# Graph layers on one core: edge scores made by one engine, and the edge rows of the index table loaded at other places

## The chip, the core and the metric

The kernel runs on one core of a Trainium2 chip. The core has five engines with queues of their own: TensorE (PE in the profile, its weight loads PEld), VectorE (DVE), ScalarE (ACT), GpSimd (POOL) and SyncE (SP), which here only issues transfers. They are ordered by semaphores. The metric is the device time of one execution in microseconds (us), lower is better.

## The reference

Eight layers follow one another on 625 nodes with 256 channels: four graph layers over the same 10,000 edges (src, dst, sorted by dst) and four expert or attention networks. The change lies in the first two and prepares the third. In short:

```
# layer 0, graph
f1  = edge_attr_54 @ w_f1a @ w_f1b;  g = edge_attr_256
m1  = f1 * g * xn[src];  m2 = m1 * g
agg = segment_sum(m1 | m2, dst)                  # 625 x 512
z0  = agg1 @ c1_wl + c1_bl + xn @ c1_wr          # layers 1 and 2
z1  = agg2 @ c2_wl + c2_bl + xn @ c2_wr
g0  = leaky(z0 @ lin1_w + b, 0.1); g1 = leaky(z1 @ lin2_w + b, 0.1)
x  += graph_norm([g0 | g1] @ cat_w + cat_b)
# layer 0, experts: mixture of the two best of 8, chosen by the mean node
# layer 1, graph: an edge score, softmax over the edges of each dst
score_e = edge_attr_128[e] . v  (+ node part of src, + constants)
```

`v` is the product of the edge weights and the attention vector, 128 numbers. Later layers need the 625 x 625 matrix `count` of how many edges lead from each node to each node.

## The kernel before

Nodes lie as 5 tiles of 125 partitions, edges as 80 columns of 125 partitions (ET = 80, TP = 125), worked on in 20 groups of four columns (NQ = 20).

`l0_gnn` has two blocks. The first (`l0e`) begins with the layer norm of x and small products, and then has two loops.

- *Counting loop* (about 25 to 80 us). For each group VectorE makes one-hot rows of dst in one of four buffers (`onehot16`, L418), ScalarE makes "ramps" of src (`steepen`, L353, four instructions of 625 columns each), and PE multiplies both into banks 0 to 6 (`tally`, L492). A tiny matmul (`mark`, L954) after each group frees the buffers; PE reads windows of node tiles, whose number depends on the data. Meanwhile POOL gathers the first node rows. At the end ScalarE copies the sums into `countT` and loads the weights `W`.
- *Edge loop* (80 to 227 us). SP loads the gates and features, POOL gathers xn[src], VectorE makes the messages `msg` and the one-hot rows `oh`, PE sums them into `agg`.

The second block (`l0m`, the dense part, 227 to 295 us) does the matrix products in five layers (`layers`, L572: c1, c2, lin1, lin2, cat), PE with five banks in turn, ScalarE copying each unit out. VectorE's order is written out by hand in L691 to L743: the places of dst and src within their tile and the split of src (L691 to L694); two subtractions that turn `countT` from sums into counts (L695 to L699); the copy of the turned places to 16 bit (L701), after which SP stores them to the DRAM table `end_rows`; small tables of spans (L703, L704); then copies of the turned count (`keep_count`), the scores and the two activations (L715). The last layer (cat) waits for both activations (`leaky`, L618). The subtraction uses the memory of `mask_s` as scratch.

The edge scores are made by two engines: POOL multiplies a quarter of the edge rows (20 columns of 128) by v in place (`weigh`, L662), and VectorE sums over the 128 (`scores`, L677). SP loads the four quarters one after another, the first ahead of the store of the places.

`l0_ffn` (295 to 380 us): as it begins, SP issues three broadcasts, each of one row of 10,000 16-bit numbers to all 125 partitions (20,000 bytes each): src, place of src and dst (`EdgeRows.load`, L2229). VectorE chooses two experts, POOL gathers their weights (1.05 MB each, L786), PE multiplies (L904, L913). VectorE makes `mask_s`, "is place number this partition", from the first broadcast (L873). `l1_gnn` uses the other two and `mask_s`.

## Time and profile before

| | us |
|---|---|
| median of 3 runs | 1029.44 (1025.28 to 1036.56) |
| profiled execution | 1030.9 |
| its span, first to last instruction | 1029.2 |
| mean granted TensorE clock | 0.793 |

| engine | busy us | share of the span |
|---|---|---|
| PE | 755.8 | 73% |
| DVE | 411.8 | 40% |
| POOL | 302.2 | 29% |
| ACT | 224.8 | 22% |

The profile is of one execution. An engine's busy time says little of what bounds a stretch; for that one reads which wait ends last there. In the timelines the first column is the start in us from the span's start, the second the duration from the first to the last of the merged instructions, then engine, line, operation, output tile, input tiles, shape and count; in brackets the idle time before and who ended it.

### The profile page before, as it was taken

To read this page: it belongs to the slowest core of one execution; us is meant where nothing else is said; L and a number is where in the kernel's file an instruction comes from. 1 tells how busy PE (TensorE), PEld (TensorE's weight loads), DVE (VectorE), ACT (ScalarE), POOL (GpSimd) and SP (SyncE) were. 2 spreads that over 40 slices of the span, in tenths; PEclk is the share of its full clock that TensorE was granted. 3 is DMA by queue.
4 is the path that set the end of the run, shared out by engine and by line. 5 is a ranking of instruction groups with operands and counts; after the bars stand their busy time and mean duration, and the time that the engine had idled before them with its cause. 6 is when DMAs were issued, how large, how long until landed. Compare 5 with 4: busy or idle time off the path is not lost. (4 is left out here: it accounts for less than half of the span.)

```text
span 1029.2 us, 11779 instructions
## 1 busy us (share of the span) xinstructions
PE 755.8 (73%) x3160; PEld 532.1 (52%) x3161; DVE 411.8 (40%) x980; ACT 224.8 (22%) x464; POOL 302.2 (29%) x259
## 2 busy tenths in 40 slices
PE   3867999989521956857977999877439880567976
PEld 1543455547321646855755777654428770445354
DVE  5313776657761255643332111343321112642610
ACT  4981000022110300006611333211012220101120
POOL 3502888604400016778803000010040114100000
PEclk8785999999755885557976999969559995785958
DMA  3217787729259203333302221000847871002000
GB/s 93 70 68 179 172 188 158 166 45 143 35 106 196 73 11 82 86 87 80 79 17 70 61 63 53 0 28 0 277 142 253 275 247 53 29 5 60 1 0 26
DMA packets 69745, 97.14 MB, mean 94 GB/s; under 512 B 20440, under 2 KB 54616, under 8 KB 68752
## 3 DMA queue, kind: packets, MB, share of 16 engines
q1 hardware_dynamic: 41245, 61.42, 23.0%
q0 software_dynamic: 24144, 27.58, 10.9%
q10 hardware_dynamic: 4314, 7.63, 2.3%
q8 instruction: 20, 0.33, 0.1%
q14 instruction: 22, 0.18, 0.1%
HBM read 83.84 MB, written 12.57 MB: 94 GB/s over the span
## 5 line engine op out<-in xcount | busy, mean ns | idle before, releaser
L334 POOL DMA_INDIRECT l0e_xg<-l_nodes,srci x80 | 107.5, 1343 | 80.4 <-DVE l0e_msg L452 49.8
L1011 POOL DMA_INDIRECT l1g_G<-l_nodes,srci x80 | 102.9, 1286 | 30.5 <-issue 24.1
L527 PE MATMUL ps<-l0e_msg,l0e_oh 125*125 125x512 f32 x192 | 90.6, 619 | 0.0
L1165 PE MATMUL ps<-l1g_wg,er_oh 125*125 125x257 f32 x192 | 51.5, 417 | 10.9 <-ACT l1g_wg L1030 8.3
L357 ACT ACTIVATE l0e_oh<-iota,l0e_past 125x625 f16<-125x625 f16 x80 | 56.8, 804 | 2.1 <-issue 1.9
L527 PEld LDWEIGHTS ps<-l0e_msg,l0e_oh 125*125 125x125 f32 x192 | 35.5, 193 | 38.7 <-issue 38.4
L1285 DVE SCALAR_TENSOR_TENSOR l1f_acc<-ps,l1f_gate,l1f_acc 125x256 f32<-125x256 f32 x40 | 19.4, 484 | 85.2 <-PE ps L1259 85.2
L1274 ACT ACTIVATE l1f_h<-ps,l1f_coefs 128x313 f32<-128x313 f32 (+1 forms) x64 | 39.2, 612 | 57.5 <-PE ps L1263 57.5
L1165 PEld LDWEIGHTS ps<-l1g_wg,er_oh 125*125 125x125 f32 x192 | 37.1, 202 | 17.9 <-issue 12.0
L516 PE MATMUL ps<-l0g_wf,l0e_feat 54*125 54x256 f32 x160 | 43.3, 415 | 2.8 <-DVE l0e_fg L447 2.8
L191 PE MATMUL ps<-ident,xn 125*128 125x125 f32 x70 | 14.6, 381 | 41.1 <-DVE xn L175 41.0
L1153 PE MATMUL ps<-l1g_at,ident 80*125 80x125 f32 x160 | 34.7, 419 | 4.6 <-DVE l1g_tick L1099 4.2
L1263 PE MATMUL ps<-xnT,l1f_w 128*128 128x312 f32 (+1 forms) x128 | 37.1, 451 | 0.6 <-DVE l1f_score L1388 0.6
L1153 PEld LDWEIGHTS ps<-l1g_at,ident 80*125 80x125 f32 x160 | 33.8, 331 | 5.5 <-DVE l1g_tick L1099 4.7
L664 POOL TENSOR_TENSOR l0m_ea<-l0m_ea,l0g_vrow 125x2560 f32<-125x2560 f32 x4 | 22.5, 5626 | 47.9 <-DMA l0m_ea<-in_edge_attr 47.9
L1871 PE MATMUL ps<-l2f_xT,l2f_w 128*128 128x128 f32 x272 | 35.5, 286 | 1.4 <-DVE l2f_xT L1811 0.8
L1871 PEld LDWEIGHTS ps<-l2f_xT,l2f_w 128*128 128x128 f32 x272 | 34.1, 200 | 4.4 <-issue 3.9
L1726 ACT ACTIVATE l2f_hT<-ps,cols 128x128 f32<-128x128 f32 x68 | 21.2, 363 | 66.8 <-PE ps L1871 65.8
L1971 PE MATMUL ps<-count,ones 125*128 125x313 f32 (+1 forms) x20 | 7.6, 548 | 38.2 <-PEq L148 38.2
L437 DVE TENSOR_TENSOR l0e_oh<-iota,dst 125x500 f32 x24 | 16.3, 680 | 47.8 <-PE ps L957 31.4
L1259 PE MATMUL ps<-l1f_w,l1f_h 128*125 128x256 f32 x160 | 35.2, 379 | 0.0
L191 PEld LDWEIGHTS ps<-ident,xn 125*128 125x128 f32 x70 | 11.8, 197 | 44.8 <-DVE xn L175 43.3
(473 smaller groups left out, 1419.7 us busy)
## 6 DMA issues: line engine op xcount, KB each, us to landing
l2f_w<-in_l2f_w SPq DMA_DIRECT2D x34, 512.0 KB, 4.4
l0e_gate<-in_edge_attr SPq DMA_DIRECT2D x20, 480.0 KB
l1f_w<-in_l1f_w SPq DMA_DIRECT2D x24, 256.0 KB, 2.7
l0m_ea<-in_edge_attr SPq DMA_DIRECT2D x4, 1200.0 KB
l_sorted<-l2f_empty SPq DMA_DIRECT2D x1, 3584.0 KB
l_results<-l2f_empty SPq DMA_DIRECT2D x1, 3328.0 KB
l2f_xb<-l_sorted ACTq DMA_DIRECT2D x19, 128.0 KB, 3.7
l0f_srow<-end_rows SPq DMA_DIRECT2D x1, 2343.8 KB
```

The source lines that it names most:

```text
L191: nc.tensor.transpose(out, m.xn[:, t, k * P:(k + 1) * P], m.ident[0:TP, 0:TP]).then_inc(st.sem("xn_turned"), 1)
L334: pool.indirect_dma_start(out=xg[b][:, u, :], out_offset=None, in_=table, in_offset=bass.IndirectOffsetOnAxis(ap=m.srci[:, 4 * q + u:4 * q ...
L357: ins = nc.scalar.activation(steep[q % 4][:, u, :], m.iota16[0:TP, 0:N], ACT.Relu, bias=past[:, 4 * q + u:4 * q + u + 1])
L516: ins = nc.tensor.matmul(m.ps[0:TP, 5 + v, u * C:(u + 1) * C], feat[b][:, (2 * v + u) * TP:(2 * v + u + 1) * TP], wf[:, :], start=True, st ...
L527: nc.tensor.matmul(m.ps[0:TP, bass.ds(tile, 1), :].rearrange("p b c -> p (b c)"), oh[b][:, u, k * TP:(k + 1) * TP], msg[b][:, u, :, :].rea ...
L1011: pool.indirect_dma_start(out=G[:, e, :], out_offset=None, in_=table, in_offset=bass.IndirectOffsetOnAxis(ap=m.srci[:, e:e + 1], axis=0),) ...
L1153: ins = nc.tensor.matmul(arow[c % 3][:, u // 4, u % 4 * TP:(u % 4 + 1) * TP], m.ident[0:ET, e:e + 1].to_broadcast([ET, TP]), at[:, :], sta ...
L1165: nc.tensor.matmul(m.ps[0:TP, bass.ds(tile, 1), 0:C + 1].rearrange("p b c -> p (b c)"), oh[:, h, u, k * TP:(k + 1) * TP], wg[h][:, u, :], ...
L1259: ins = nc.tensor.matmul(m.ps[0:TP, k % 8, 0:C], src[:, j, part * TP:(part + 1) * TP], w[:, j, :], start=j == 0, stop=j == kin - 1)
L1263: ins = nc.tensor.matmul(m.ps[:, k % 8, 0:b - a], w[:, j, c * P:(c + 1) * P], src[:, j, a:b], start=j == 0, stop=j == kin - 1)
L1274: nc.scalar.activation(hT[layer][e][:, c, a:b], m.ps[:, k % 8, 0:b - a], ACT.Relu, bias=bias, scale=scale)\
L1871: ins = nc.tensor.matmul(m.ps[:, 2 + c // 2 * 2 + h, (c % 2) * P:(c % 2 + 1) * P], w1[h][:, (k * 4 + c) * P:(k * 4 + c + 1) * P], xT[h][:, ...
```

## The change

Six things together.

1. POOL's four products are gone. VectorE makes each score by itself: one multiply-and-add instruction per column of 128 (80 of them), with a settle (a wait on its own results) on every fourth.
2. The edge rows of the scores go into two buffers of a quarter each in place of one of four quarters. Load 2 and 3 wait until a buffer is scored.
3. Places, split of src, the spans and the 16-bit copy move into the counting loop, which is split into four loops on VectorE and two on PE. The store of the places goes with them.
4. The src broadcast moves there too (in two halves, into memory of `W` and `countT`), and VectorE makes `mask_s` there. The load of `rows` moves from ScalarE's queue to SP's, behind the halves.
5. The broadcasts of places and dst move into the dense part, on SP's queue between edge loads 1 and 2. `EdgeRows` is allocated earlier; its memory serves the edge loop as `oh` and `msg`.
6. In the dense part buffers are shared: z, h and the subtraction's scratch in one, g and the layer before it in `aggT`. ScalarE waits for the subtraction before its first write. The second third of VectorE's order changes: the first 8 columns of quarter 2 are scored between the two activations, the other 12 after the second; 8 of quarter 3 ahead of the x additions, and 12 after them. `mark` writes partition 96 in place of 0.

```diff
@@ l0_gnn, first block, SP
+                sp.wait_ge(s("ends16"), 1)
+                sp.dma_start(m.end_rows.rearrange("n t p -> t n p"), ends16[:, :, :]).then_inc(s("end_rows"), 16)
+                sp.wait_ge(s("end_rows"), 16)
+                for j in range(2):
+                    ends = m.end_rows[0].rearrange("t p -> (t p)")[j * EH:(j + 1) * EH]
+                    start_bands(sp, srow[j], ends[None, :].to_broadcast([TP, EH]), s(f"srow{j}"))
+                sp.dma_start(m.rows[:, :], A["rows"][None, :].to_broadcast([P, NROW])).then_inc(s("rows_in"), 16)
...
@@ ScalarE
                 act.wait_ge(s("counted"), 1)
+                act.wait_ge(s("masked"), 2)
...
@@ VectorE
+                onehots(0, 1)
+                place_of(1, m.dst)
+                steps.settle()
+                pl.split(nc, steps, m.inside["src"], m.src)
+                place_of(0, m.src)
+                onehots(1, 2)
+                dve.wait_ge(s("ends_turned"), 1)
+                steps(nc.vector.tensor_copy(ends16[:, :, :], m.ps[0:ET, 7, 0:3 * TP].rearrange("t (n p) -> t n p", n=3)), s("ends16"))
+                pairs = pl.counts[:, :, :].rearrange("p (q h) k -> p q h k", h=2)
+                steps.do(nc.vector.tensor_tensor(pl.some[NQ // 2][:, :, :], pairs[:, :, 0, :], pairs[:, :, 1, :], ALU.add))
+                steps.do(nc.vector.tensor_copy(m.words2[:, :], pl.spans(nc, m, steps, NQ // 2, m.windows2)))
+                onehots(2, 4)
+                for j in range(2):
+                    dve.wait_ge(s(f"srow{j}"), 32)
+                    steps(nc.vector.tensor_scalar(m.mask_s[:, j * EH:(j + 1) * EH], srow[j], m.pcol[0:TP, :], None, ALU.is_equal),
+                          s("masked"))
+                onehots(4, 5)
...
@@ PE
+                tallies(0, 1)
+                pe.wait_ge(s("places"), 2)
+                for j, ends in enumerate((place[:, 0, :], place[:, 1, :], m.dst[:, :])):
+                    ins = nc.tensor.transpose(m.ps[0:ET, 7, j * TP:(j + 1) * TP], ends, m.ident[0:TP, 0:TP])
+                ins.then_inc(s("ends_turned"), 1)
+                tallies(1, NQ // 4)
...
@@ second block, SP
-                start_bands(sp, ea[:, 0:EQ, :], ea_d[:, 0:EQ, :], s("ea0"))
-                sp.wait_ge(s("ends16"), 1)
-                sp.dma_start(m.end_rows.rearrange("n t p -> t n p"), ends16[:, :, :]).then_inc(s("end_rows"), 16)
-                for j in range(1, 4):
-                    start_bands(sp, ea[:, j * EQ:(j + 1) * EQ, :], ea_d[:, j * EQ:(j + 1) * EQ, :], s(f"ea{j}"))
-                sp.wait_ge(s("end_rows"), 16)
+                for j in range(2):
+                    start_bands(sp, ea[j][:, :, :], ea_d[:, j * EQ:(j + 1) * EQ, :], s(f"ea{j}"))
+                rows.load(m, sp)
+                for j in range(2, 4):
+                    sp.wait_ge(s("scored"), j - 1)
+                    start_bands(sp, ea[j % 2][:, :, :], ea_d[:, j * EQ:(j + 1) * EQ, :], s(f"ea{j}"))
...
@@ ScalarE
+                act.wait_ge(s("countT_made"), 1)
...
@@ VectorE
-                def scores(j):
-                    dve.wait_ge(s("weighed"), j + 1)
-                    steps(nc.vector.tensor_reduce(m.score_e[:, j * EQ:(j + 1) * EQ], ea[:, j * EQ:(j + 1) * EQ, :], AX.X, ALU.add))
+                def scores(j, first, last):
+                    if first == 0:
+                        dve.wait_ge(s(f"ea{j}"), 32)
+                    for e in range(first, last):
+                        steps(nc.vector.tensor_tensor_reduce(waste[:, e % 4, :], ea[j % 2][:, e, :], vrow[:, :], 1.0, 0.0, ALU.mult,
+                                                             ALU.add, m.score_e[:, j * EQ + e:j * EQ + e + 1]),
+                              s("scored") if e == EQ - 1 else None)
+                        if e % 4 == 3:
+                            steps.settle()
...
-                scores(0)
+                scores(0, 0, EQ)
                 keep_count(1)
-                scores(1)
+                scores(1, 0, EQ)
                 for j in range(2):
                     dve.wait_ge(s("mlp_evac"), 12 + 4 * j)
                     for c in range(KC):
-                        steps(nc.vector.scalar_tensor_tensor(g[j][:, c, :], pre[j][:, c, :], 0.1, pre[j][:, c, :],
+                        steps(nc.vector.scalar_tensor_tensor(g[j][:, c, :], g[j][:, c, :], 0.1, g[j][:, c, :],
                                                              ALU.mult, ALU.max), s("leaky"))
                     keep_count(2 + j)
-                scores(2)
+                    scores(2, j * EQ // 2 // 4 * 4, (EQ // 2 // 4 * 4) if j == 0 else EQ)
...
                 keep_count(4)
-                scores(3)
+                scores(3, 0, 8)
                 for t in range(NT):
                     dve.wait_ge(s("hn_turned"), 2 * t + 2)
                     steps(nc.vector.tensor_tensor(m.x[:, t, :], m.x[:, t, :],
                                                   m.ps[0:TP, t, 0:C], ALU.add))
+                scores(3, 8, EQ)
```

## Rows read from the trace of the kernel before

**Rows 1.** Table by stages; columns: stretch, us, busy by engine, clock, DMA share, GB/s.

```profile
25.00:80.00 55.00, 43.25 (x241) 26.17 (x240) 12.85 (x35) 48.63 (x70) 16.01 (x13) 0.81 0.22 66
...
227.00:295.00 68.00, 46.09 (x186) 34.42 (x186) 51.88 (x79) 15.05 (x27) 23.48 (x6) 0.81 0.47 77
...
295.00:380.00 85.00, 45.81 (x171) 34.85 (x171) 26.86 (x87) 12.04 (x26) 5.30 (x6) 0.72 0.53 113
```

**Rows 2.** Timeline of ScalarE and groups of PE by line, counting loop.

```profile
28.28 37.54 ACT L357 ACTIVATE l0e_oh<-iota,l0e_past 125x625 f16<-125x625 f16 x53 [0.26 <-PE ps L957]
...
L495 PE MATMUL ps<-l0e_oh,l0g_agg 125*125 125x500 f16 x52 | 18.9, 444 | 8.3 <-ACT l0e_oh L357 8.0
```

**Rows 3.** Timeline of VectorE: a one-hot of the counting loop, and the mask.

```profile
57.57 0.68 DVE L419 TENSOR_TENSOR l0e_msg<-iota,dst 125x500 f16 x1 [1.20 <-issue]
...
347.92 2.82 DVE L873 TENSOR_SCALAR mask_s<-l0f_srow,pcol 125x10000 bf16<-125x10000 f16 x1
```

**Rows 4.** Timeline of VectorE, dense part.

```profile
226.96 0.71 DVE L687 TENSOR_REDUCE l0m_place<-pl_above 125x80 f32<-125x320 f32 x1 [8.51 <-PEq L268]
...
230.22 3.40 DVE L696 TENSOR_TENSOR mask_s<-l0g_countT 125x3120 f32<-125x3120 f32 x1
...
237.71 5.63 DVE L703 TENSOR_TENSOR pl_some<-pl_counts 1x50 f32<-1x50 f32 x1
...
247.08 2.81 DVE L679 TENSOR_REDUCE score_e<-l0m_ea 125x20 f32<-125x2560 f32 x1
```

**Rows 5.** Timeline of POOL, dense part: its first product.

```profile
237.69 5.60 POOL L664 TENSOR_TENSOR l0m_ea<-l0m_ea,l0g_vrow 125x2560 f32<-125x2560 f32 x1 [37.23 <-DMA l0m_ea<-in_edge_attr]
```

**Rows 6.** Query of the activations' tile: min, median, max in ns.

```profile
L715 DVE SCALAR_TENSOR_TENSOR l0m_g<-l0m_pre x4: 797/3104/6180, 258.5 to 271.4; 128x625 f32<-128x625 f32 x4
```

**Rows 7.** Timeline of PE, dense part.

```profile
239.88 0.71 PE L596 MATMUL ps<-ident,l0g_countT 125*125 125x125 f32 x5
...
254.15 4.38 PE L626 MATMUL ps<-l0m_z,l0g_W 128*128 128x313 f32 x16
...
272.26 10.29 PE L626 MATMUL ps<-l0m_g,l0g_W 128*128 128x313 f32 x32 [4.57 <-DVE l0m_g L715]
...
289.93 2.50 PE L635 MATMUL ps<-ident,l0m_h 128*125 128x128 f32 x10 [6.83 <-ACT l0m_h L655]
```

**Rows 8.** Timeline of POOL and PE, expert network; then the gather's landing.

```profile
311.22 1.12 POOL L786 DMA_INDIRECT l0f_expert<-in_l0f_experts,l0f_row_idx  x1 [12.52 <-DVE l0f_row_idx L853]
...
315.36 4.63 PE L894 MATMUL ps<-l0f_b,l0f_wdT 8*125 8x256 f32 x10 [0.35 <-ACT l0f_wdT L803]
...
335.70 10.97 PE L904 MATMUL ps<-xnT,l0f_expert 128*128 128x313 f32 x32 [15.72 <-DMA l0f_expert<-in_l0f_experts,l0f_row_idx]
...
347.27 8.68 PE L904 MATMUL ps<-xnT,l0f_expert 128*128 128x313 f32 x32 [0.59 <-DMA l0f_expert<-in_l0f_experts,l0f_row_idx]
...
DMA to landing us min/median/max: 24.3/24.3/24.3
```

**Rows 9.** Table by stages with DMA, last two columns share and GB/s.

```profile
241.00:257.00 16.00, 16.00 (x68) 11.84 (x67) 10.54 (x25) 5.22 (x10) 7.88 (x2) 1.00 1.09 173
...
297.00:311.00 14.00, 3.89 (x16) 3.34 (x16) 7.31 (x30) 1.94 (x7) 1.43 (x2) 0.50 1.01 193
...
300.00:302.00 2.00, 1.56 (x8) 1.16 (x6) 0.45 (x2) 0.82 (x2) 0.00 (x0) 0.50 0.72 150
...
302.00:304.00 2.00, 0.00 (x0) 0.00 (x0) 1.45 (x1) 0.51 (x2) 0.00 (x0) 0.50 1.38 300
...
313.50:335.50 22.00, 5.00 (x11) 3.21 (x11) 0.94 (x5) 1.55 (x2) 0.42 (x1) 0.50 0.96 205
```

**Rows 10.** Query of the marker's line: min, median, max in ns.

```profile
L957 PE MATMUL ps<-zeros x100: 158/159/160, 28.1 to 526.0; 1*1 1x1 bf16 x100
```

**Rows 11.** Timeline of VectorE: multiply-and-add with accumulator, 256 columns.

```profile
385.64 0.42 DVE L1046 CUSTOM_DVE_ANT_0 l1g_wg<-xn,qrow 125x256 f32<-125x256 f32 x1
...
386.10 0.42 DVE L1046 CUSTOM_DVE_ANT_0 l1g_wg<-xn,qrow 125x256 f32<-125x256 f32 x1
```

## What I predict, and why

> **What bounds the kernel now.** I read the table of the stages first, because the change touches three of them: the counting loop (25 to 80 us), the dense part of the first layer (227 to 295) and the expert network behind it (295 to 380) [rows 1]. PE is busy 43 of 55, 46 of 68 and 46 of 85 us, so in the last two nearly half of the time is waiting, and what ends those waits is the question.
>
> Counting loop. ScalarE is busy 48.6 of 55 us: its ramps (L357) run 53 in a row in 37.54 us, and PE's idle time in the loop ends on them (8.0 of 8.3 us in the larger group) [rows 2]. VectorE is busy 12.85 us [rows 1] and runs ahead: its one-hot for the 17th group of four is made at 57.57 [rows 3]. With four ramps per group at 0.71 us each, ScalarE gives that group's ramps at about 28.3 + 13 x 2.83 = 65 us. So VectorE has some 7 us of slack there.
>
> Dense part. VectorE starts at 226.96 with the places and the source split and reaches the first subtraction of the counts (L696) only at 230.22. After the second one comes L703, an addition of 50 numbers on one partition, at 237.71: it takes 5.63 us [rows 4]. POOL's product of 2560 columns starts at 237.69 and takes 5.60 [rows 5]; both end at 243.3. The activation (L715) is the same story: the four of them last from 0.80 to 6.18 us and start from 258.5 to 271.4 [rows 6]. They hold up PE: it finishes the fourth layer at 254.15 + 4.38 = 258.5 and starts the last matrix layer at 272.26, 4.57 us of this put down to L715 [rows 7]. So the dense part is bound by VectorE standing still beside POOL.
>
> Expert network. PE has done its bias products at 315.36 + 4.63 = 320.0 and starts the first expert at 335.70, after 15.72 us of waiting for the gather that POOL issued at 311.22; its landing takes 24.3 us [rows 8]. Ahead of it run three broadcasts of 125 x 20,000 bytes (srow, places, drow: 7.5 MB in all), which SP issues as the stage begins at 295. The DMA engines are full: share 1.01 at 193 GB/s before the gather, 0.96 at 205 with it [rows 9]. At 193 GB/s the three alone need 39 us, and the gather shares with them. This is the largest stall that the change reaches.
>
> **The change, part by part.**
>
> *Source mask and places in the counting loop.* VectorE gets 230.22 - 226.96 = 3.3 us of places and split, some 2.8 us for spans, 0.55 for the copy and a mask in two halves. The same mask for places to row numbers took 2.82 us over 10000 columns [rows 3]. That is 9.5 us more work in a loop where it is busy 12.85 of 55. The first lump stands where VectorE waits for free buffers anyway, the second (about 3 us at 36) only takes slack. The mask needs the srow broadcast: places are out at about 36, the small store and its wait take it to 39, and 2.5 MB at 193 GB/s are 13 us, so it lands near 54; VectorE comes there at about 56 and the next ramps are due at 65. PE gets three transposes (under 1 us). All is hidden: 0, and if the cover were gone, up to 3 us. The row broadcast moves from ScalarE's queue to SP's, which has nothing to load until 80: 0. The marker matmul (0.16 us each, 100 of them [rows 10]) now writes partition 96. No row shows that form; as a bound, half as long again on the 60 or so that pace a loop is 5 us, and nothing else in its shape changes: I take 0.
>
> *POOL's four products leave.* VectorE then runs unhindered: L703 and its followers are in the loop, each L715 costs 0.80 or less, 0.73 in a row. If nothing else happened, the last matrix layer could start at about 259.1 + 1.5 = 260.6 instead of 272.3: a gain of 11.7. It is not what I expect, because of the next two.
>
> *Scores one edge column at a time.* 80 multiply-and-add instructions of 128 columns. The nearest rows have 256 columns and start at 385.64 and 386.10 with the read of the accumulator between them [rows 11], a cycle of 0.46. With 128 columns less at the 0.96 columns per ns that L696 shows (3120 in 3.40 us, less its fixed part) the cycle is 0.33; these rows wait for each result and the new ones for every fourth, for which I take 0.02 off: 0.31 us, with bounds of 0.25 (nothing but columns and the same fixed part halved) and 0.46 (no gain from the shorter row). Twenty are 6.2 us against 2.8 for the reduction [rows 4].
>
> The Trainium skill, Vector Engine (DVE) Microarchitecture Reference, section 7 (Points that are easy to get wrong), says that the form with two SBUF sources that are not bf16 runs at half throughput. The rows read two f32 tiles and cycle in 0.46 us, where 256 columns at half rate would be 0.53 by themselves, so the trace speaks against it here. By the rule one score would take 0.44, and the sum below would come out 2.6 us higher (20 of them on the path).
>
> VectorE's order now: countT_made at 226.96 + 7.1 = 234.0 (two subtractions of 3.4 and three small copies; ScalarE's first write to the shared buffer now waits for it, at about the moment at which PE has its first unit ready, and PE has five banks to run ahead: nothing); first count copy at 240.7, once PE has turned it at 239.88 [rows 7]; scores(0) 241.5 to 247.7; count copy at 249.5 behind what PE turns after its second layer; scores(1) to 256.5; first activation to 258.0, count copy to 258.8. Then come the first 8 of scores(2), and *behind them in VectorE's order the second activation*, for which PE's last layer waits.
>
> *The two other broadcasts in the dense part.* SP issues edge loads 0 and 1, then places and drow (5.0 MB), then waits for scores(0) before it issues load 2 into the buffer just freed. On one queue the transfers run one after another. Load 0 was asked for at 226.96 and POOL woke at 237.69 [rows 5]. Each further load is 1.28 MB at 173 GB/s = 7.4 us, the broadcasts 5.0 MB at 193 GB/s = 25.9 us [rows 9]. So load 1 lands at 245.1 and load 2 at 237.7 + 7.4 + 25.9 + 7.4 = 278.4. VectorE stands at scores(2) from 258.8 to 278.4. Bounds for the landing: 269 and 286, if the broadcasts moved all the time at the 300 or the 150 GB/s of their best and worst 2 us [rows 9]. Then 8 x 0.31 = 2.5, the second activation 1.5: last layer at 282.4 against 272.26, **+10.1**. Load 3 lands 7.4 us after load 2, before its use near 298. The rest of scores(2), 3.7 us, lies under the last layer (10.3 us).
>
> *End of the part.* From the last layer on all steps are the same until the x additions: the first 8 of scores(3) (2.5 us) stand where 2.8 us stood, beside ScalarE's scaling and PE's turning of h (289.93 [rows 7]). The other 12 now stand behind the additions, with nothing beside them: 3.7, less 0.1 of the additions: **+3.6**. Dense part: +13.7.
>
> *Expert network without broadcasts.* The gather is alone: issued at 311.22, 1.12 us of issue, 3.3 us around it (what load 0 has beside its 7.4), 1.05 MB at 205 GB/s = 5.1 us: landed at 320.7, a hair behind PE's 320.0. Expert 0 gains 15.0. The second lands at 325.8, before PE needs it, so its 0.59 us go too. PE ran the first expert in 10.97 us against 8.68 for the second [rows 8], because it started at the low level of the clock (0.50 in the stretch before it [rows 9], 1.2 GHz) after the long idle time; with work up to 320.0 in front I take half of the 2.3 us back (bounds 0 and all). Sum: 15.0 + 0.6 + 1.2 = **-16.8**. The mask's 2.82 us in this stage lay under PE: 0.
>
> Sum: +13.7 - 16.8 = -3.1. The profiled execution took 1030.9 us (span 1029.2 and 1.7 around it), 1.5 more than the median of the three runs, 1029.4. So 1027.8 in its own terms and about 1026.5 for a median.
>
> **The rivals.**
>
> *A. The second activation isn't held up* (load 2 lands before 259, or broadcasts and load run side by side). For: POOL's gather did share with SP's transfers, so a shared engine is possible. Against: these are on one queue, and the engines are full with one queue alone [rows 9]. Then the last layer starts at 258.8 + 2.5 + 1.5 = 262.8, -9.5; +3.6; -16.8: -22.7, 1007. A part of it (landing at 269) gives 1017.
>
> *B. The expert gather is slow by itself* and doesn't gain what I count. For: it moves only 1.05 MB in 24.3 us, and POOL's queue is used nowhere else for rows this long. Against: the rate with both is 205 GB/s, hardly above the broadcasts' own 193, so they divide one pot. If the gather went on for 24 us, the stall would only have been copied into the dense part: +13.7, 1043. It decides once the landing takes over 14 us; at that length the time is 1030.
>
> *C. The counting loop grows.* Code for the loops is now four and two times in the program, the srow wait or partition 96 costs something on the path: +3 to +8 with all else as forecast, 1030 to 1035. For: VectorE waits for a broadcast in the middle of an in-order stream. Against: 7 us of slack.
>
> That the stall beside POOL stays is no case: its products are gone.
>
> **How the numbers follow.** Main case 0.55 with 1020 to 1033 as its own range (landing of load 2 from 274 to 284, 0.25 to 0.38 per score, the clock). A and its part 0.20, B 0.10, C 0.15. The range goes from 1013 to 1038: below it stands most of A, above it most of B. About 1% (10 us) is what a measurement can tell here, as the three runs differ by 11 (1025.3 to 1036.6): faster than 1019 is A and a piece of the main case, 0.22; slower than 1040 is B and a tail of C, 0.11; within 0.67.
>
> **What would show it.** Right: in the changed trace the expert gather lands within 10 us and PE's wait for it is under 2 us; L703 takes 0.2 us; PE stands idle before the last layer until near 282, released by an activation, and VectorE before it by the edge load; the score instructions cycle at 0.31 us; 3.7 us of scores stand after the x additions. Wrong: a last layer that starts near 263 (A), a gather over 14 us (B), a counting loop that ends after 81 (C).

## The result, and the profile after

| | before | changed |
|---|---|---|
| median, us | 1031.64 (20 runs, 1025.25 to 1045.06) | 1038.81 (20 runs, 1034.80 to 1045.39) |
| profiled execution, span | 1030.9, 1029.2 | 1036.4, 1034.7 |
| granted clock, mean | 0.793 | 0.799 |

The ratio is 1.0072, 95% interval 1.0049 to 1.0095: slower by 0.7%, where 1026.5 us and a range of 1013 to 1038 were forecast. Measured again on another chip the ratio was 1.0008 (0.9967 to 1.0048). So the change costs some 7 us in the medians of the first chip and nothing that can be told on the second; neither shows a gain. The forecast was added to the median of the first three runs of the kernel before, 1029.4; over 20 runs it is 1031.6, so 2.2 of the 12.3 us between forecast and median were lost with the figure it started from.

I read the result by layers first. Each layer begins with the statistics of its norm on VectorE, so the differences between these starts say where the time went (us, from the profiled executions):

| stretch | before | changed | difference | forecast |
|---|---|---|---|---|
| first layer, graph | 286.3 | 301.4 | +15.1 | +13.7 |
| first layer, experts | 85.2 | 68.1 | -17.1 | -16.8 |
| second layer, graph and experts | 288.6 | 286.8 | -1.8 | 0 |
| third layer, graph | 53.1 | 61.1 | **+8.1** | **0** |
| all behind it | 307.5 | 308.7 | +1.2 | 0 |
| span (with 8.6 ahead of the first norm) | 1029.2 | 1034.7 | +5.5 | -3.1 |

The two parts for which a gain or loss was forecast came out within 1.5 us of it each. In this pair of executions the sign was turned in a layer that the change doesn't touch. One execution of each is thin for the last row, as the experiments show: the stretch right behind the third graph layer, up to the next norm, took 164.0 us here, 164.7 in the changed kernel, and 169.6 to 173.3 in the eleven executions that follow on other chips, the same kernel before among them.

The table by stages of the changed kernel, same columns as [rows 1]. The first line answers the counting loop, the second the dense part (it is now 83.8 us long), the third the expert network.

```profile
25.00:80.00 55.00, 41.95 (x244) 25.72 (x242) 20.68 (x62) 48.64 (x70) 16.79 (x13) 0.90 0.49 116
226.20:310.00 83.80, 44.89 (x183) 33.99 (x183) 38.65 (x206) 15.09 (x27) 0.97 (x2) 0.77 0.68 121
310.00:378.10 68.10, 45.14 (x171) 34.76 (x171) 24.23 (x87) 12.03 (x26) 5.30 (x6) 0.78 0.09 32
```

PE's busy time per stage is within 1.3 us of what it was (41.95, 44.89 and 45.14 us), and ScalarE's in the counting loop is the same (48.64). VectorE has 7.8 us more in the counting loop (20.68 against 12.85). The DMA share shows the move: 0.49 in the counting loop, 0.68 in the dense part, 0.09 in the expert network (0.22, 0.47, 0.53 before).

**Counting loop.** Timeline of VectorE, and of ScalarE at its end:

```profile
36.64 0.19 DVE L455 TENSOR_TENSOR pl_some<-pl_counts 1x50 f32<-1x50 f32 x1
...
56.28 1.52 DVE L460 TENSOR_SCALAR mask_s<-l0g_W,pcol 125x5000 bf16<-125x5000 f16 x1
...
58.98 1.52 DVE L460 TENSOR_SCALAR mask_s<-l0g_countT,pcol 125x5000 bf16<-125x5000 f16 x1 [1.18 <-DMA l0g_countT<-end_rows]
...
79.64 0.59 ACT L382 ACTIVATE l0g_countT<-ps 125x500 f32<-125x500 f32 x1 [6.11 <-PE ps L971]
```

The added work cost nothing. The second half of the mask waited 1.18 us for its broadcast, well ahead of the ramps, and the loop's sums were copied at 79.64. The first line is the addition that took 5.63 us beside POOL in [rows 4]: 0.19 us here, where POOL does not multiply. (The third experiment has it in its old place.) The marker with its new partition, where [rows 10] had 158/159/160 ns:

```profile
L979 PE MATMUL ps<-zeros x100: 157/159/161, 28.0 to 523.1; 1*1 1x1 bf16 x100
```

**Dense part.** Timeline of VectorE in the changed kernel (L714 the scores, L740 the activation, L747 the statistics of the last layer's output, L169 the next norm):

```profile
226.27 3.40 DVE L726 TENSOR_TENSOR l0m_zz<-l0g_countT 125x3120 f32<-125x3120 f32 x1
...
241.05 0.28 DVE L714 CUSTOM_DVE_ANT_0 l0m_waste<-l0m_ea,l0g_vrow 125x128 f32<-125x128 f32 x1
...
241.26 0.29 DVE L714 CUSTOM_DVE_ANT_0 l0m_waste<-l0m_ea,l0g_vrow 125x128 f32<-125x128 f32 x1
...
254.86 1.53 DVE L740 SCALAR_TENSOR_TENSOR l0m_aggT<-l0m_aggT 128x625 f32<-128x625 f32 x2
...
281.23 0.29 DVE L714 CUSTOM_DVE_ANT_0 l0m_waste<-l0m_ea,l0g_vrow 125x128 f32<-125x128 f32 x1 [24.06 <-DMA l0m_ea<-in_edge_attr]
...
283.17 1.53 DVE L740 SCALAR_TENSOR_TENSOR l0m_aggT<-l0m_aggT 128x625 f32<-128x625 f32 x2
...
295.60 2.00 DVE L747 BATCH_NORM_STATS2 l0m_hstat<-l0m_zz 128x6 f32<-128x125 f32 x10 [7.33 <-ACT l0m_zz L691]
...
305.26 0.29 DVE L714 CUSTOM_DVE_ANT_0 l0m_waste<-l0m_ea,l0g_vrow 125x128 f32<-125x128 f32 x1
...
310.01 1.73 DVE L169 BATCH_NORM_STATS2 stats<-x 125x6 f32<-125x256 f32 x5 [1.88 <-PEq L148]
```

VectorE stands 24.06 us at the first score of quarter 2, whose edge load is queued behind the broadcasts. The second activation comes 28.3 us after the first, and PE waits 26.12 us for it (below). The kernel before had two waits at this place, 4.57 us for the activation in [rows 7] and this one ahead of it, for VectorE's copy of the count, together 12.36:

```profile
266.31 1.38 PE L596 MATMUL ps<-ident,l0g_countT 125*125 125x125 f32 x5 [7.79 <-DVE count L684]
```

The trace of the changed kernel has these landings: edge load 1 at 246.3, the broadcasts at 261.0 and 274.0, edge load 2 at 281.2. The table by stages (last two columns DMA share and GB/s) for two stretches up to that landing, and then from the landing of load 1 to that of the second broadcast:

```profile
241.00:257.00 16.00, 16.00 (x68) 11.81 (x67) 12.32 (x87) 5.22 (x10) 0.00 (x0) 1.00 1.01 204
257.00:281.20 24.20, 1.64 (x10) 1.15 (x8) 0.17 (x1) 1.04 (x2) 0.00 (x0) 0.64 0.93 169
...
246.30:274.00 27.70, 12.34 (x56) 9.18 (x54) 7.77 (x46) 5.22 (x10) 0.00 (x0) 0.82 0.96 185
```

Timeline of PE and of POOL's gather, dense part and expert network, and the gather's landing (before: [rows 7], [rows 8]):

```profile
253.71 4.38 PE L666 MATMUL ps<-l0m_zz,l0g_W 128*128 128x313 f32 x16
...
284.76 10.19 PE L666 MATMUL ps<-l0m_aggT,l0g_W 128*128 128x313 f32 x32 [26.12 <-DVE l0m_aggT L740]
...
326.34 1.13 POOL L810 DMA_INDIRECT l0f_expert<-in_l0f_experts,l0f_row_idx  x1 [12.52 <-DVE l0f_row_idx L877]
...
330.47 4.62 PE L916 MATMUL ps<-l0f_b,l0f_wdT 8*125 8x256 f32 x10 [0.36 <-ACT l0f_wdT L827]
335.03 19.05 PE L926 MATMUL ps<-xnT,l0f_expert 128*128 128x313 f32 x64
...
DMA to landing us min/median/max: 6.2/7.0/7.9
```

Without broadcasts ahead of them the two gathers land in 6.2 and 7.9 us, 7.0 in the middle (24.3 before), and PE goes from the bias products into both experts without a wait: 19.05 us in one piece, where [rows 8] had 15.72 of waiting, then 10.97 + 0.59 + 8.68.

**Third graph layer.** The table by stages for the whole layer, first of the kernel before, then of the changed one, with the stretch in which they part:

```profile
668.67:721.73 53.06, 37.26 (x146) 25.53 (x146) 19.00 (x68) 6.33 (x17) 4.73 (x9) 0.79 0.04 13
```

```profile
664.86:726.00 61.14, 45.40 (x146) 29.65 (x146) 18.99 (x68) 6.32 (x17) 4.73 (x9) 0.67 0.03 12
...
690.60:707.70 17.10, 16.30 (x39) 9.52 (x39) 0.48 (x3) 2.04 (x6) 0.36 (x1) 0.50 0.00 0
```

The same 146 matmuls take 45.40 us in place of 37.26; VectorE, ScalarE and POOL are busy as long as before. For 17.1 us the granted clock is 0.50 (1.2 GHz), with PE busy 16.30 of them. The same products in the two timelines, before and changed:

```profile
696.39 1.13 PE L1554 MATMUL ps<-l2g_W,xnT 128*125 128x256 f32 x4
...
702.92 5.47 PE L1571 MATMUL ps<-l2g_adj,l2g_h 125*64 125x313 f32 x20 [1.00 <-ACT l2g_h L1484]
```

```profile
696.53 2.07 PE L1576 MATMUL ps<-l2g_W,xnT 128*125 128x256 f32 x4
...
704.53 7.01 PE L1593 MATMUL ps<-l2g_adj,l2g_h 125*64 125x313 f32 x20 [0.80 <-ACT l2g_h L1506]
```

Two questions were open then: are the causes in the dense part those that I named, and is the layer's 8 us a result of the change or of chance?

### The profile page after: what moved, and what is told of

Its sections match the earlier page's. It is cut to its first block and busy times, and to the rows that moved or that the text cites. A ratio compares the mean times of both kernels' runs of the same rounds, so it can differ in the third digit from the quotient of the medians.

```text
span 1034.7 us, 11938 instructions
## 1 busy us (share of the span) xinstructions
PE 762.5 (74%) x3160; PEld 535.1 (52%) x3161; DVE 405.4 (39%) x1137; ACT 224.9 (22%) x464; POOL 279.6 (27%) x255
## 5 line engine op out<-in xcount | busy, mean ns | idle before, releaser
L572 PE MATMUL ps<-er_drow,er_oh 125*125 125x512 f32 x192 | 90.0, 616 | 0.0
L370 ACT ACTIVATE er_oh<-iota,l0e_past 125x625 f16<-125x625 f16 x80 | 56.8, 803 | 2.2 <-issue 1.9
L572 PEld LDWEIGHTS ps<-er_drow,er_oh 125*125 125x125 f32 x192 | 35.3, 192 | 38.4 <-issue 38.1
L666 PE MATMUL ps<-l0m_aggT,l0g_W 128*128 128x313 f32 (+1 forms) x64 | 20.0, 455 | 26.9 <-DVE l0m_aggT L740 26.1
L1748 ACT ACTIVATE l2f_hT<-ps,cols 128x128 f32<-128x128 f32 x68 | 21.2, 363 | 69.8 <-PE ps L1893 68.7
L561 PEld LDWEIGHTS ps<-l0g_wf,l0e_feat 54*125 54x125 f32 x160 | 30.0, 198 | 8.4 <-DVE l0e_fg L484 2.8
L474 DVE TENSOR_TENSOR er_oh<-iota,dst 125x500 f32 x24 | 16.3, 679 | 46.1 <-PE ps L979 30.8
```

The costliest lines, as they stand in the source:

```text
L370: ins = nc.scalar.activation(steep[q % 4][:, u, :], m.iota16[0:TP, 0:N], ACT.Relu, bias=past[:, 4 * q + u:4 * q + u + 1])
L561: ins = nc.tensor.matmul(m.ps[0:TP, 5 + v, u * C:(u + 1) * C], feat[b][:, (2 * v + u) * TP:(2 * v + u + 1) * TP], wf[:, :], start=True, st ...
L572: nc.tensor.matmul(m.ps[0:TP, bass.ds(tile, 1), :].rearrange("p b c -> p (b c)"), oh[b][:, u, k * TP:(k + 1) * TP], msg[b][:, u, :, :].rea ...
```

## Experiments

None of these kernels leaves a part of the computation out. They ran on three chips: the first four on one, the next four on a second, the last three on a third; each ratio is to the kernel before on the same chip. Where absolute times are compared, they are of the profiled executions. The ratio of the changed kernel to the kernel before was 1.0072 on one chip and 1.0008 on another, so ratios from different chips can't be compared to better than some 6 us. The part ahead of the dense part, which no experiment edits, also differs from one execution to the next: from the first norm to the first instruction of the dense part it takes 214.9 to 218.3 us in the four executions with the code of before, and 214.0 to 218.0 in the nine others. So I give the dense part by itself, from PE's first turning of the sums (L601 before, L645 in the changed kernel) to the next norm: 67.9 us before and 83.8 in the changed kernel.

**1. Edge loads ahead of the broadcasts.**

```diff
-                rows.load(m, sp)
                 for j in range(2, 4):
                     sp.wait_ge(s("scored"), j - 1)
                     start_bands(sp, ea[j % 2][:, :, :], ea_d[:, j * EQ:(j + 1) * EQ, :], s(f"ea{j}"))
+                rows.load(m, sp)
```

> The changed kernel with one thing moved: SP issues edge loads 2 and 3 ahead of the broadcasts of places and dst, instead of behind them. Theory A (the second activation stands behind scores of quarter 2, whose load stands behind 5 MB of broadcasts on the same queue): load 2 lands near 257 instead of 281, the last layer starts near 262 instead of 284.8, the dense part is 22 to 23 us shorter, the expert gather is still free of the broadcasts (they end near 290, it is issued near 304), and the kernel takes 1038.8 - 22 = about 1016 us, well under the kernel before. Theory B (the late start of the last layer has another cause, and what the change lost lies in later stages): the last layer starts at most 5 us earlier and the time stays at 1034 or more. In between (1020 to 1028) the broadcasts would run into the expert gather again.

Ratio 0.9796 (0.9732 to 0.9859); 1018.46 us. PE in this kernel:

```profile
257.05 5.27 PE L666 MATMUL ps<-l0m_aggT,l0g_W 128*128 128x313 f32 x19 [1.98 <-DVE l0m_aggT L740]
```

(The view ends within the layer, which has 32.) The last layer starts at 257.05 against 284.76, and the first graph layer takes 271.9 us against 301.4. Of these 29.5 us, 3.6 lie ahead of the dense part; the dense part takes 57.9 us against 83.8, so 25.9 us are the edit's, where 22 to 23 had been expected, and load 2 lands at 253.5 against 281.2. The expert network still takes 68.7, its gathers landing in 6.7 us. So the place of the broadcasts in SP's queue, one line of code, is the whole of the added stall; they are needed only in the second graph layer and are early enough here.

**2. Both activations ahead of quarter 2.**

```diff
                     keep_count(2 + j)
-                    scores(2, j * EQ // 2 // 4 * 4, (EQ // 2 // 4 * 4) if j == 0 else EQ)
+                scores(2, 0, EQ)
```

> The changed kernel with VectorE's order alone altered: both activations stand ahead of the scores of quarter 2; the transfers stay where they are. Theory A: the last layer starts near 260, but the scores of quarter 2 still wait for the load that lands near 281, and the statistics of h are queued behind them, so they start near 286 instead of 295.6: 9 to 10 us gained, about 1029. Theory B (the order on VectorE is not what holds the layer): no change, 1037 to 1040.

Ratio 0.9922 (0.9891 to 0.9953); 1032.32 us. VectorE and PE:

```profile
283.22 0.29 DVE L714 CUSTOM_DVE_ANT_0 l0m_waste<-l0m_ea,l0g_vrow 125x128 f32<-125x128 f32 x1 [21.64 <-DMA l0m_ea<-in_edge_attr]
...
260.85 8.68 PE L666 MATMUL ps<-l0m_aggT,l0g_W 128*128 128x313 f32 x32 [1.63 <-DVE l0m_aggT L740]
...
294.86 2.50 PE L675 MATMUL ps<-ident,l0m_zz 128*125 128x128 f32 x10 [24.78 <-ACT l0m_zz L696]
```

The last layer starts 23.9 us sooner, but VectorE meets the same late load one step further on, ahead of the statistics, and PE now waits 24.78 us for the scaled h. The graph layer gains 8.9 us (292.5 against 301.4; the dense part 8.3), about the length of the last layer (8.68). In an order written out by hand, passing a wait on only moves it to the next thing behind it.

**3. The kernel before with the scores made by VectorE alone** (POOL's products out, one multiply-and-add per column with a settle on every fourth, its scratch in the memory of `xn`, nothing else).

```diff
-                for j in range(4):
-                    weigh(j)
...
-                    dve.wait_ge(s("weighed"), j + 1)
-                    steps(nc.vector.tensor_reduce(m.score_e[:, j * EQ:(j + 1) * EQ], ea[:, j * EQ:(j + 1) * EQ, :], AX.X, ALU.add))
+                    dve.wait_ge(s(f"ea{j}"), 32)
+                    for e in range(EQ):
+                        steps(nc.vector.tensor_tensor_reduce(waste[:, e % 4, :], ea[:, j * EQ + e, :], vrow[:, :], 1.0, 0.0, ALU.mult,
+                                                             ALU.add, m.score_e[:, j * EQ + e:j * EQ + e + 1]))
...
```

> The kernel before with one part of the change alone: POOL's four products are left out and VectorE makes each score with one multiply-and-add of 128 columns; all loads, places and broadcasts stay as before. Theory A (VectorE stood still beside POOL; the shared stall is 5.4 us at the spans and 11.7 at the activations): the small addition takes 0.2 us instead of 5.6, each activation 0.8 or less, the last layer starts near 262 instead of 272.3, and the dense part is 10 us shorter less up to 2 us for longer scores at its end. The expert gather still waits behind the broadcasts, and since these start earlier with the stage, that wait keeps its length. Sum: 1031.6 - 8 = about 1023. Theory C (nothing is gained, since VectorE's own scores take the place of the stall): within 2 us of the kernel before.

Ratio 0.9897 (0.9809 to 0.9985); 1032.24 us. VectorE's addition of 50 numbers, which took 5.63 us here beside POOL's product, and PE:

```profile
235.28 0.19 DVE L701 TENSOR_TENSOR pl_some<-pl_counts 1x50 f32<-1x50 f32 x1
...
258.24 8.68 PE L627 MATMUL ps<-l0m_g,l0g_W 128*128 128x313 f32 x32 [1.63 <-DVE l0m_g L713]
...
322.45 11.29 PE L902 MATMUL ps<-xnT,l0f_expert 128*128 128x313 f32 x32 [15.89 <-DMA l0f_expert<-in_l0f_experts,l0f_row_idx]
```

The last layer starts at 258.24 (272.26 before), but the dense part began 2.4 us sooner: counted from there it is 33.7 us against 45.3, 11.6 sooner. The graph layer gains 13.5 us, of which 11.0 lie in the dense part (56.9 against 67.9); these are the scores' part of the change alone, where 8 to 10 had been expected. The wait for the gather stays, 15.89 us. This kernel's third graph layer takes 61.1 us, though nothing of the change but the scores is in it.

**4. The changed kernel with its two broadcasts moved into the expert network**, where they stood before.

```diff
             sp.dma_start(b2[:, :], A["L0_ffn_b2"]).then_inc(s("small"), 16)
+            rows.load(m, sp)
```

(and `rows.load` taken out of the dense part)

> The changed kernel with the two remaining broadcasts put back to the beginning of the expert network (the source broadcast and the mask stay in the counting loop); edge loads 2 and 3 then stand alone behind 0 and 1. Theory A: the last layer starts near 262 (-22.5 against the changed kernel); the expert gather shares with 5 MB instead of 7.5, so that it lands some 15 to 20 us after its issue instead of about 8: +8 to +12. Sum 1038.8 - 22.5 + 10 = about 1026. Theory B: the last layer starts as late as in the changed kernel, 1038 or more. If the gather is not slowed at all by 5 MB, 1016.

Ratio 0.9858 (0.9792 to 0.9924); 1026.78 us. PE, and the gather's landing:

```profile
321.10 19.36 PE L926 MATMUL ps<-xnT,l0f_expert 128*128 128x313 f32 x64 [11.49 <-DMA l0f_expert<-in_l0f_experts,l0f_row_idx]
...
DMA to landing us min/median/max: 20.1/20.1/20.1
```

The same 1.05 MB land in 7.0 us with no broadcast ahead, in 20.1 behind two of them and in 24.3 behind three. The wait grows with what stands ahead, the gather being the same: 80.1 us for the expert network, between 68.1 and 85.2. The dense part takes 58.0 us, as in the first experiment: that the broadcasts leave the place between the edge loads is what counts there, not where they go.

**5 and 6. The kernel before and the changed kernel again, on a second chip**, to see the third graph layer twice for each.

> The kernel before, unchanged, profiled once more. In its first profile the third graph layer (layer 2's graph part, from its norm to the norm behind it) took 53.1 us; in the changed kernel's and in four other kernels with the same code there it took 60.9 to 61.1, all of the difference on TensorE at the low clock level (0.50) while it was busy. Theory P (the 8 us are where the clock's falls happen to lie against that stretch, not the change): the kernel before can take 61 there as well, and then a profiled execution of it is near 1038. Theory Q (the change causes them): the kernel before takes 53 again, near 1030.

> The changed kernel, unchanged, once more and timed beside the kernel before on one chip. Theory P: the third graph layer takes 53 or 61 us, and the two kernels are within 1% of each other, the changed one 1 to 3 us faster where both have the same 61 (its first layers end 2 us sooner: 378.1 against 380.1 us). Theory Q: it takes 61, and the changed kernel is 6 to 8 us slower.

Before: 53.1 us again for the third graph layer (one execution, 1034.56 us). Changed: 61.1 again, with a median of 1042.6 and the ratio 1.0008 (0.9967 to 1.0048). The layer's length is thus no chance of one execution. The medians on this chip are the same within the measurement. The stretch behind the layer is another matter. The table by stages for it, the kernel before in its first execution and in this one:

```profile
721.73:885.77 164.04, 88.14 (x519) 76.91 (x520) 44.35 (x143) 25.43 (x79) 37.06 (x42) 0.74 0.59 197
...
718.57:890.42 171.85, 88.73 (x519) 76.84 (x520) 44.03 (x143) 25.43 (x79) 37.34 (x42) 0.75 0.59 188
```

The engines are busy as long within 0.6 us and the mean clock is within 0.01, yet it took 7.8 us more. The changed kernel has 164.7 and 170.0 us for it. Whether this goes with the chip or with the execution isn't shown, but it is as large as the difference in the third graph layer.

**7. The changed kernel with a delay of 1.1 us ahead of the third graph layer** (a memset of memory that the layer overwrites later).

```diff
+            steps.do(nc.vector.memset(res[:, :, :], 0.0))
             norm_vector(nc, m, dve, st, steps)
```

> The changed kernel with one VectorE memset of 1280 columns (about 1.1 us) and its wait put ahead of the norm of the third graph layer; nothing is left out. Theory P: a shift by 1.1 us brings the stretch to the position against the clock's falls that the kernel before had in its first profile; the layer then takes 53 + 1 = 54 us instead of 61, and the kernel gets 6 to 7 us faster by waiting 1.1. Theory Q, or a clock that has nothing to do with where the stretch begins: 61 + 1 = 62 us, 1 us slower.

The layer takes 56.0 us from its norm on, 5.1 less than without the delay. In the total it is not to be seen: ratio 1.0018 (0.9986 to 1.0049), and the fourth stretch behind it took 3.3 us more in this execution (173.3 against 170.0).

**8. Loads first, and all scores of quarters 2 and 3 under the last layer.** The edit of the first experiment, and:

```diff
-                    scores(2, j * EQ // 2 // 4 * 4, (EQ // 2 // 4 * 4) if j == 0 else EQ)
+                scores(2, 0, EQ)
+                scores(3, 0, EQ)
```

(the two later calls of `scores(3, ...)` taken out)

> The kernel of e1_loads_first with all scores of quarters 2 and 3 put between the second activation and the statistics of h, where VectorE waits for the last layer (8.7 us of PE work). The scores are 40 x 0.24 = 9.5 us. Theory A: the 12 that stood behind the x additions (2.9 us) leave the path, the last layer starts 1.9 us sooner since the first 8 of quarter 2 leave its front, and the statistics start up to 2 us late because 9.5 us of scores and two copies don't fit in the wait: 2 to 4 us faster than e1_loads_first, near 1015. If the tail was hidden anyway: the same as e1_loads_first, 1018.

Ratio **0.9715** (0.9636 to 0.9794); 1013.08 us. The median is the lowest of all, but its interval overlaps that of the first experiment, and of the two profiled executions this one is the slower (1016.1 against 1015.2 us). In the dense part the new order is worth 1.1 us (56.8 against 57.9), where 2 to 4 had been expected. The third graph layer takes 53.2 us here (61.1 in the first experiment), with all of the change in place. Scores of both quarters reach a little past the last layer: PE waits 8.72 us for the scaled h where 6.90 would do.

**9. As the eighth, but 12 of quarter 3's scores moved into VectorE's wait for the turned h.**

```diff
-                scores(3, 0, EQ)
+                scores(3, 0, 8)
...
                 keep_count(4)
+                scores(3, 8, EQ)
                 for t in range(NT):
```

> Changed kernel with the edge loads ahead of the broadcasts, both activations ahead of all scores of quarter 2, and now quarter 3 split again: 8 of its scores under the last layer, 12 in the wait for the turned h ahead of the x additions. Theory (waits in the dense part decide): the statistics start as soon as ScalarE's copy of the last unit is there, some 1.9 us sooner than in e8, and the 12 scores fit in the wait for PE, so the third graph layer starts 1 to 2 us sooner than in e8: 1011 to 1013 if that layer takes 53 us as in e8. Rival (the third graph layer takes 53 or 61 us by where it starts against the falls of the clock): the total is 1011 to 1013 or 1019 to 1021, whatever was gained in the dense part; the layer tells which.

Ratio 0.9797 (0.9665 to 0.9928); 1019.73 us. PE:

```profile
276.79 2.50 PE L675 MATMUL ps<-ident,l0m_zz 128*125 128x128 f32 x10 [6.90 <-ACT l0m_zz L696]
```

The edit did what it was for: the wait is 6.90, and the graph layer takes 273.5 us against 274.6 (the dense part 55.5 against 56.8). The third graph layer took 61.2 us, and the profiled execution is the slower one (1020.2 against 1016.1 us). By the medians' intervals the two kernels can't be told apart, all the more on two chips.

**10 and 11. A delay ahead of the third graph layer: 1.1 us in the kernel before, 0.5 us (a memset of 512 columns) in the changed kernel.**

> Kernel before with one memset of 1280 columns, 1.1 us, ahead of the norm of the third graph layer. Theory (that layer's length depends on where it starts against the falls of the granted clock, not on the change): it started 0.6 us behind the last fall and took 53.1 us; at 1.7 us behind it takes 61, as in the changed kernel, and the run is 6 to 9 us slower than before. Rival (the change itself made that layer longer, or chance of the run): it takes 53 and the run is 1.1 us slower.

> Changed kernel with one memset of 512 columns, some 0.5 us, ahead of the norm of the third graph layer. Theory (start against the falls of the granted clock): it starts 2.0 us behind the last fall in place of 1.6, which is where e8 started (1.94) and took 53.2 us; so the layer takes 53 to 56, and the run is 0 to 7 us faster than the changed kernel, ratio to before 0.994 to 1.001. Rival: it takes 61 and the run is 0.5 us slower than the changed kernel.

The tenth missed: the layer took 53.0 us. The medians didn't show the delay either, 1.0006 (0.9963 to 1.0049). The eleventh came out as the theory has it. Its row of the table by stages, and the same product as above:

```profile
669.15:722.16 53.01, 37.06 (x146) 25.17 (x146) 18.99 (x69) 6.33 (x17) 4.17 (x8) 0.79 0.04 13
...
695.96 1.13 PE L1577 MATMUL ps<-l2g_W,xnT 128*125 128x256 f32 x4
```

With half a microsecond more waiting in the changed kernel the layer took 8.1 us less. The whole execution did not: it took 1043.2 us, with 172.8 in the stretch behind the layer. The median is 1037.64, ratio 0.9971 (0.9923 to 1.0018).

All profiles together: the layer's length against the time from the last fall of the granted clock to 0.50 before it (as the traces' clock records have it) to the layer's first instruction of the norm.

| start behind the fall, us | executions | layer, us |
|---|---|---|
| 0.6, 0.7 | before, twice | 53.1, 53.1 |
| 1.45 to 1.8 | changed twice, experiments 1, 2, 3, 9 | 61.0 to 61.2 |
| 2.0, 2.0, 2.45 | experiments 8, 10, 11 | 53.2, 53.0, 53.0 |
| 3.2 | experiment 7 | 56.0 |
| 5.2 | experiment 4 | 60.9 |

Thirteen executions, and no kind of kernel goes with one length: 61 occurs with the code of before (the third experiment), 53 with all of the change (the eighth, the eleventh). So the changed code is not what makes the layer long. The relation to the falls is weaker evidence. It was drawn up after the eighth execution; of the three that followed, the eleventh came out as it said ahead of time, the ninth fits it, and the tenth landed at 2.0 where 1.7 had been aimed at, because the fall itself came elsewhere, so its forecast of 61 went untested. The lengths do not lie in one band each, most points have one execution, and only 0.2 us separates 61 from 53. The fourth experiment fits the others if one counts to the end of the low stretch in which the layer starts: that end comes 11.8 to 12.2 us behind the start where the layer takes 61, the fourth experiment's 11.9 among them, 11.2 to 11.7 or 13.0 to 13.1 where it takes 53, and 13.9 where it takes 56. Why the chip lowers the clock in one alignment and not in the other isn't settled by these runs: PE had been busy 18.21 of the 25.74 us before the fall at 690.6 in the changed kernel, and 18.22 of the same 25.74 us in the eleventh, where no fall came.

## Why the prediction was wrong

The sum by parts held, and the step that failed is its silent last term: that everything from the second layer on takes what it took before, so that 0 stands for it. In the profiled executions it was +7.5 us (-1.8, +8.1 in the third graph layer, where the clock was at its low level for 17.1 us, and +1.2). With that, and 1.1 from the first layer, the span went from the forecast -3.1 to +5.5, and the execution came out at 1036.4; the median is 1038.8, 0.8 above the range's end. The range had no term for it: its bounds were made of the load's landing, the score cycle, the clock in the expert network, and the rivals. How far the median owes its place to this layer stays open: on the second chip the layer differs by 8.0 us in the profiled executions and the medians do not, and the stretch behind it moved by up to 9 us from one execution to another.

The steps, one by one:

- *Counting loop, 0*: held. The dense part begins at 226.19 against 226.96, a difference well within that between executions of one code (214.9 to 218.3 us from the first norm to there). Rival C fell: no part of the loop grew, and the marker kept its 159 ns.
- *POOL's products leave*: held. The addition of 50 numbers takes 0.19 us; the third experiment gives the part alone as -11.0 us in the dense part. Counted from the start of that part, its last layer begins after 33.7 us, and the 260.6 that I had worked out stands for 33.6: 11.6 us sooner than before, where I had 11.7.
- *Score cycle, 0.31 us within 0.25 and 0.46*: mis-sized. Starts are 0.21 us apart and 0.33 across a settle, 0.24 on the mean, below my lower bound. I had scaled the columns and kept a fixed part per instruction; the rows show the next score starting together with the read of the one before. The price was small, since only 8 of them stand on the path: 0.5 us too much there and 1.0 too much at the end (+2.6 against +3.6). The half rate that the Trainium skill names for two such sources (Vector Engine (DVE) Microarchitecture Reference, section 7) doesn't show here: 128 columns at half of the 0.96 per ns of the subtraction's row would fill 0.27 us, an estimate, and the whole cycle is 0.21. The row calls the instruction CUSTOM_DVE_ANT_0, so whether it is the form that the page means isn't shown.
- *Load 2 lands at 278.4 and holds the second activation, +10.1*: the mechanism is as described, the size 3.6 us short. Landed at 281.2, and counted from the start of the dense part 55.0 us against 51.4. By the landings the two broadcasts took 27.7 us, 181 GB/s in place of the 193 of [rows 9], which is 1.8 of the 3.6 us; the other two come from edge loads 0 and 1 (11.7 and 8.4 us where I had 10.7 and 7.4), and load 2 itself took 7.2 of the 7.4 us that I had given it. The last layer started 13.3 us later in its part than before (58.6 against 45.3). Rival A, that the activation isn't held, fell here; it is what the first experiment makes true by another order of the queue, and the eighth too. It had 1007 for it, 0.978 of the 1029.4 it was worked out from, and the ratios of the two are 0.9796 and 0.9715.
- *End of the part, +3.6*: +2.6.
- *Expert network, -16.8*: -17.1, and it stands on what I had named: the wait of 15.7 gone, 0.6 at the second gather, and only 0.6 of the 1.2 us from the clock (19.05 against 10.97 + 8.68). Rival B fell: the gather alone lands in 7.0 us. The fourth experiment closes it from the other side with 20.1.
- *Within 1%*: this held on both chips. But my likeliest case lay below before, and on the first chip the change is slower by more than the interval leaves open.

In short: the change takes a stall of 16 us out of the expert network and lets the one in the dense part grow from 12.36 to 26.12 us. What VectorE alone would gain there (11.0 us in the third experiment) is eaten twice over by a load that stands behind 5 MB which nobody needs soon (25.9 us of the dense part between the changed kernel and the first experiment).

## What to carry to other kernels

Before a large transfer is moved to where the queue "has time", list what is queued behind it and who waits for that: here one call put behind a loop is worth 25.9 us of the dense part, and the transfer is early enough in either place. In an in-order stream written by hand, work that waits for data belongs behind everything that the critical engine waits for, and under that engine's longest run. And a forecast of a change that shifts the rest of a kernel in time needs a term for the rest: on this kernel a stage of 53 us that nothing touched differed by 8 us with its alignment, and the one behind it by up to 9 us between executions. A median of three runs is a thin base for a forecast of 3 us: with 20 runs it moved by 2.2.

## What the runs showed of the hardware

- A stage with the same 146 matmuls takes 53.0 to 53.2 or 60.9 to 61.2 us, by whether the granted clock falls to 0.50 within it; with a delay of 0.5 us ahead of it 61.1 became 53.0, in one execution with the delay and two without. Whether the medians follow is open: changed kernel 1.0072 and 1.0008 on two chips, with the short delay 0.9971 on a third.
- A stretch of 164.0 us, with the engines busy as long within 0.6 us and the mean clock within 0.01, took 7.8 us more in another execution of the same kernel on another chip (DMA at 188 GB/s in place of 197).
- An addition of 50 numbers on VectorE took 5.63 us beside a POOL product of 2560 columns and 0.19 in the same place without it; POOL's four products out of the way were worth 11.0 us of a dense part of 67.9.
- Multiply-and-add with accumulator over 128 columns of f32 cycles in 0.21 us (20 in 4.8 with a settle on every fourth); over 256 columns, with a settle on each, it was 0.46.
- A gather of 1.05 MB on POOL's queue lands in 7.0, 20.1 or 24.3 us with nothing, 5.0 or 7.5 MB ahead of it on SP's queue: the queues share the engines in fact.
- Two broadcasts of 20,000-byte rows (5.0 MB) took 27.7 us behind an edge load, 181 GB/s (the stretch has share 0.96), and the kernel before has 193 GB/s (1.01) in the stretch of its broadcasts.
